# Layer 0 of a four-layer graph network: the edge mask moves from TensorE into the evacuation, and the maximum is subtracted on GpSimd and VectorE

### What is the reference?

```python
def _L0_gnn_ref(xx_anchor, input, adj, weight):
    anchor_adj = jnp.einsum('md,de,ne->mn', xx_anchor, weight, input)
    scores = jnp.where(adj > 0, anchor_adj, NEG_PAD)
    atten = jax.nn.softmax(scores / 0.07, axis=1)
    return atten @ input
...
h = jnp.maximum(_layernorm(x, axis=-1), 0.0)
x = x + _L0_gnn_ref(h, L0_gnn_input, adj, L0_gnn_weight)
```

### What was edited?

The scores matmuls become three per tile; the negated identity and the bf16 mask are gone. ScalarE makes the uint8 edge from the int32 adjacency (Sign). VectorE evacuates: it writes edge - 1 + score to SBUF, where the scores carry a factor of 2^-64 (folded into the weight, taken back in the exponential's scale), so that -1 stands for no edge. The running maximum, now in PSUM, is kept from SBUF. The subtraction goes to GpSimd, and for every fourth pair (in the last block every second) to VectorE; ScalarE first copies the block's maximum from PSUM to SBUF. SBUF holds a ring of 28 pairs, the values run 27 pairs behind the scores, two PSUM pair buffers are left for the scores, and the loops over blocks are unrolled. Three scratch tiles of later layers move into the arena.

```diff
@@ -31,6 +34,11 @@
 GROUPS = TILES // GROUP
 SAVE = 12
 SAVES = TILES // SAVE
+STEPS_A = BLOCKS_A * PAIRS
+HELD = 28
+LAG = HELD - 1
+SUB_LAG = LAG - 2
+CONV_LEAD = 2
...
+        def two_banks(i):
+            return ps[:, i * 512:(i + 2) * 512].rearrange("p (q w) -> p q w", q=2)[:, :, 0:WA]
+        run_max = two_banks(4)
+        def scores(n):
+            return two_banks(2 * (n % 2))
+        def held(n):
+            return S[:, 2 * (n % HELD):2 * (n % HELD) + 2, :]
...
+        def on_dve(n):
+            b, t = n // PAIRS, n % PAIRS
+            return t % 4 == 3 if b < BLOCKS_A - 1 else t % 2 == 1
...
+            for n in range(STEPS_A):
+                b, t = n // PAIRS, n % PAIRS
+                if t == 0:
+                    pool.wait_ge(max_spread, b + 1)
+                if not on_dve(n):
+                    pool.tensor_tensor(held(n), held(n), max_of(b).unsqueeze(1).to_broadcast([P, 2, WA]),
+                                       ALU.subtract).then_inc(sub_done, 1)
...
+            def gen(n):
+                b, t = n // PAIRS, n % PAIRS
                 if t == 0:
                     pe.wait_ge(g_in, 16 * (b + 1))
-                if not isinstance(n, int) or n >= 3:
-                    pe.wait_ge(evac_done, n - 2)
-                if t % 2 == 0:
-                    pe.wait_ge(not_made, b * GROUPS + t // 2 + 1)
...
+                    pe.wait_ge(evac_done, n - 1)
+                g_hi = G[:, (b % 2) * 2 * WA:(b % 2) * 2 * WA + WA]
+                g_lo = G[:, (b % 2) * 2 * WA + WA:(b % 2 + 1) * 2 * WA]
                 for q in range(2):
-                    o = bank(2 * (t % 3) + q, WA)
+                    o = bank(2 * (n % 2) + q, WA)
                     c = slice((2 * t + q) * P, (2 * t + q + 1) * P)
-                    m = (2 * (t % 2) + q) * WA
                     pe.matmul(o, key_hi[:, c], g_hi, start=True, stop=False)
                     pe.matmul(o, key_hi[:, c], g_lo, start=False, stop=False)
-                    pe.matmul(o, key_lo[:, c], g_hi, start=False, stop=False)
-                    mm = pe.matmul(o, negI[:, :], notb[:, (t // 2) % 3, m:m + WA], start=False, stop=True)
+                    mm = pe.matmul(o, key_lo[:, c], g_hi, start=False, stop=True)
                 mm.then_inc(scores_ready, 1)
...
             pe.wait_ge(key_split, 2)
             pe.wait_ge(g_made, BLOCKS_A)
-            for t in range(PAIRS):
-                gen(0, t)
-            row_max_t(0)
-            row_max_b(0)
-            pe.wait_ge(val_in, 16)
-            pe.wait_ge(wx_ready, 1)
-            def step_a(b):
-                gen(b + 1, 0)
-                gen(b + 1, 1)
-                for t in range(PAIRS - 1):
-                    av(b, t)
-                    if t + 2 < PAIRS:
-                        gen(b + 1, t + 2)
-                row_max_t(b + 1)
-                av(b, PAIRS - 1, (0,))
-                row_max_b(b + 1)
-                av(b, PAIRS - 1, (1,))
-            with pe.Fori(0, BLOCKS_A - 2) as b:
-                step_a(b)
-            step_a(BLOCKS_A - 2)
-            for t in range(PAIRS):
-                av(BLOCKS_A - 1, t)
-                if t in (PAIRS - 6, PAIRS - 3, PAIRS - 1):
-                    turn_block(0, (t - PAIRS + 6 + 1) // 3)
+            for n in range(STEPS_A + LAG):
+                if n < STEPS_A:
+                    gen(n)
+                if n % PAIRS == 1 and PAIRS <= n < STEPS_A + PAIRS:
+                    row_max_b(n // PAIRS - 1)
+                if n == LAG:
+                    pe.wait_ge(val_in, 16)
+                    pe.wait_ge(wx_ready, 1)
+                if n >= LAG:
+                    av(n - LAG)
+                if n % PAIRS == 0 and PAIRS <= n < STEPS_A + PAIRS:
+                    row_max_t(n // PAIRS - 1)
...
-            def evac(b, t):
...
-            def save(b, g):
...
-            def exps(b, t):
...
+            def edges(m):
+                c = m // 3
+                act.wait_ge(adj_in[m % 3], 16 * (m // 3 + 1))
+                if m % 3 == 0 and c >= 2:
+                    act.wait_ge(saved[c % 2], 16 * (c // 2))
+                    act.wait_ge(evac_done, (c - 1) * SAVE // 2)
+                act.activation(edge[:, c % 2, (m % 3) * GROUP * WA:(m % 3 + 1) * GROUP * WA], adjb[:, m % 3, :],
+                               ACT.Sign).then_inc(edge_made, 1)
+            def spread_max(b):
+                act.wait_ge(mb_ready, b + 1)
+                if 1 <= b < BLOCKS_A - 1:
+                    act.wait_ge(sub_done, b * (PAIRS - PAIRS // 4))
+                    act.wait_ge(sub_late, b * (PAIRS // 4))
+                act.activation(max_of(b), bank(max_bank(b), WA), ACT.Copy).then_inc(max_spread, 1)
+            def exps(n):
+                if on_dve(n):
+                    act.wait_ge(sub_late, dve_count[n])
+                else:
+                    act.wait_ge(sub_done, pool_count[n])
+                act.activation(held(n), held(n), ACT.Exp, scale=1.0 / (TEMPERATURE * UNIT)).then_inc(exp_done, 1)
+            for m in range(CONV_LEAD):
+                edges(m)
+            for n in range(STEPS_A + LAG):
+                m = n // 2 + CONV_LEAD
+                if n % 2 == 0 and m < BLOCKS_A * GROUPS:
+                    edges(m)
+                if n % PAIRS == 2 and PAIRS <= n < STEPS_A + PAIRS:
+                    spread_max(n // PAIRS - 1)
+                if 0 <= n - LAG + 1 < STEPS_A:
+                    exps(n - LAG + 1)
...
-            def no_edge(b, g):
...
-                    dve.wait_ge(save_made, m - 2)
-                dve.tensor_scalar(notb[:, g % 3, :], adjb[:, g % 3, :], 0, None, ALU.is_le).then_inc(not_made, 1)
...
+            def evac(n):
+                t = n % PAIRS
                 dve.wait_ge(scores_ready, n + 1)
-                src = ps[:, 2 * (t % 3) * 512:(2 * (t % 3) + 2) * 512].rearrange("p (q w) -> p q w", q=2)[:, :, 0:WA]
+                dve.wait_ge(edge_made, n // 2 + 1)
+                if n >= HELD:
+                    dve.wait_ge(av_done, n - HELD + 1)
+                c, k = n // (SAVE // 2), n % (SAVE // 2)
+                dve.scalar_tensor_tensor(
+                    out=held(n), in0=edge[:, c % 2, k * 2 * WA:(k + 1) * 2 * WA].rearrange("p (q w) -> p q w", q=2),
+                    scalar=1.0, in1=scores(n), op0=ALU.subtract, op1=ALU.add).then_inc(evac_done, 1)
+            def keep_max(n):
+                t = n % PAIRS
+                dve.wait_ge(evac_done, n + 1)
                 if t == 0:
-                    dve.tensor_copy(run_max[:, :, :], src).then_inc(max_done, 1)
+                    dve.tensor_copy(run_max, held(n)).then_inc(max_done, 1)
                 else:
                     dve.wait_ge(max_done, n)
-                    dve.tensor_tensor(run_max[:, :, :], run_max[:, :, :], src, ALU.max).then_inc(max_done, 1)
...
                 dve.wait_ge(max_done, (b + 1) * PAIRS)
-                dve.tensor_tensor(part_max[:, :], run_max[:, 0, :], run_max[:, 1, :], ALU.max).then_inc(part_ready, 1)
+                dve.tensor_tensor(part_max, last_max[:, 0, :], last_max[:, 1, :], ALU.max).then_inc(part_ready, 1)
...
                 dve.wait_ge(mT_ready, b + 1)
...
-            def sub(b, t):
-                if t == 0:
-                    dve.wait_ge(mb_ready, b + 1)
-                dve.wait_ge(evac_done, b * PAIRS + t + 1)
-                dve.tensor_tensor(S[:, 2 * t:2 * t + 2, :], S[:, 2 * t:2 * t + 2, :],
-                                  bank(7, WA).unsqueeze(1).to_broadcast([P, 2, WA]), ALU.subtract
-                                  ).then_inc(sub_done, 1)
+            def sub_last(t):
+                n = (BLOCKS_A - 1) * PAIRS + t
+                dve.wait_ge(max_spread, BLOCKS_A)
+                dve.tensor_tensor(held(n), held(n), bank(max_bank(BLOCKS_A - 1), WA).unsqueeze(1).to_broadcast(
+                    [P, 2, WA]), ALU.subtract).then_inc(sub_late, 1)
+            def sub(n):
+                dve.wait_ge(max_spread, n // PAIRS + 1)
+                dve.wait_ge(evac_done, n + 1)
+                dve.tensor_tensor(held(n), held(n), max_of(n // PAIRS).unsqueeze(1).to_broadcast([P, 2, WA]),
+                                  ALU.subtract).then_inc(sub_late, 1)
...
-            def step_a(b):
-                sub(b, 1)
-                keep_max(b + 1, 0)
-                sub(b, 2)
-                keep_max(b + 1, 1)
-                sub(b, 3)
-                sub(b, 4)
-                for t in range(PAIRS):
-                    if t + 5 < PAIRS:
-                        sub(b, t + 5)
-                    if t % 2 == 0:
-                        g = t // 2 + 2
-                        if g < GROUPS:
-                            no_edge(b + 1, g)
-                        elif t < PAIRS - 2 and not (isinstance(b, int) and b == BLOCKS_A - 2):
-                            no_edge(b + 2, g - GROUPS)
-                    if t + 2 < PAIRS:
-                        keep_max(b + 1, t + 2)
-                row_max(b + 1)
-                sub(b + 1, 0)
```

(195 more changed lines are left out.)

26 lines of the change are left out of this document (10 added, 16 removed).

### What does the profiler show before the change?

How to read it: one execution, slowest core, us unless ns; L and a number is a source line. 1 busy time by engine, 2 the same in 40 slices (tenths; PEclk the granted TensorE clock), 3 DMA queues, 4 the chain that set the end, 5 groups by cost and what they waited for, 6 DMA issues and landing times.

```text
span 2880.5 us, 58439 instructions
## 1 busy us (share of the span) xinstructions
PE 2759.6 (96%) x22274; PEld 2593.2 (90%) x22274; DVE 2303.3 (80%) x3259; ACT 1026.2 (36%) x1355; POOL 1.2 (0%) x9
## 2 busy tenths in 40 slices
PE   5899999999999999899999997999999979999999
PEld 3688888888888888799999997999999979999998
DVE  5788888888888888788888886888888868887877
ACT  5777777777777778500001001011111110000000
POOL 0000000000000000000000000000000000000000
PEclk8999999999999999999999998999999989999999
DMA  6644454445444543022222211222221212222222
GB/s 256 234 174 169 184 189 176 169 180 190 178 169 179 189 170 143 2 83 68 67 68 82 67 67 51 67 67 76 74 67 67 67 50 76 74 73 77 67 83 78
DMA packets 69599, 328.88 MB, mean 114 GB/s; under 512 B 6320, under 2 KB 7216, under 8 KB 68784
## 3 DMA queue, kind: packets, MB, share of 16 engines
q1 hardware_dynamic: 69424, 326.26, 31.7%
HBM read 279.84 MB, written 46.40 MB: 113 GB/s over the span
## 4 chain that ended last, share of the span: by engine, by line
PE 93%; DVE 4%; DMA 1%; ACT 1%; issue 1%; SPq 0%; DVEq 0%; ACTq 0%
PE ps L484 54%; PE ps L412 17%; PE ps L384 5%; PE ps L387 5%; PE ps L386 4%; PE ps L385 4%; PE ps L342 1%; PE ps L345 1%; DMA stage<-adj_dram 1%; DVE run_max L820 1%; PE ps L332 1%; PE ps L402 1%; DVE stats L740 0%; ACT arena L590 0%; DVE part_max L824 0%
## 5 line engine op out<-in xcount | busy, mean ns | idle before, releaser
L954 DVE SCALAR_TENSOR_TENSOR arena<-arena,T,key_hi 128x768 f32<-128x768 uint8 (+1 forms) x1152 | 1143.8, 1016 | 270.3 <-PE ps L484 265.9
L484 PE MATMUL ps<-U,arena 128*128 128x129 f32 x9216 | 1036.4, 275 | 18.3 <-DVE arena L954 18.3
L484 PEld LDWEIGHTS ps<-U,arena 128*128 128x128 f32 x9216 | 1034.8, 192 | 21.4 <-issue 11.9
L412 PE MATMUL ps<-U,arena 128*128 128x129 f32 x4608 | 575.9, 275 | 1.7 <-ACT arena L618 1.7
L412 PEld LDWEIGHTS ps<-U,arena 128*128 128x128 f32 x4608 | 565.6, 192 | 1.9 <-ACT arena L618 1.9
L484 PEld LDWEIGHTS ps<-stage,arena 128*128 128x128 f32 x4608 | 518.5, 192 | 13.8 <-issue 8.3
L484 PE MATMUL ps<-stage,arena 128*128 128x129 f32 x4608 | 519.7, 276 | 11.4 <-DVE arena L954 11.4
L820 DVE TENSOR_TENSOR run_max<-run_max,ps 128x768 f32<-128x768 f32 x368 | 350.4, 952 | 165.1 <-PE ps L387 156.8
L605 ACT ACTIVATE arena<-ps 128x768 f32<-128x768 f32 x384 | 309.8, 807 | 214.9 <-PE ps L412 196.3
L833 DVE TENSOR_TENSOR arena<-arena,ps 128x768 f32<-128x768 f32 x384 | 359.5, 947 | 17.1 <-PE ps L402 17.1
L384 PE MATMUL ps<-G,key_hi 128*128 (+1 forms) x768 | 349.5, 455 | 10.6 <-ACT arena L605 7.1
(11 more groups left out here) (107 smaller groups left out, 926.9 us busy)
## 6 DMA issues: line engine op xcount, KB each, us to landing
stage<-adj_dram SPq DMA_DIRECT2D x192, 768.0 KB, 5.8
key_hi<-mask_scr SPq DMA_DIRECT2D x96, 1152.0 KB, 5.6
mask_scr<-stage SPq DMA_DIRECT2D x64, 576.0 KB, 3.1
G<-g_scr SPq DMA_DIRECT2D x14, 384.0 KB, 3.7
X<-x_dram SPq DMA_DIRECT2D x4, 768.0 KB, 9.3
arena<-keys_dram SPq DMA_DIRECT2D x1, 3072.0 KB, 17.2
g_scr<-key_lo SPq DMA_DIRECT2D x8, 384.0 KB, 2.8
U<-values_dram SPq DMA_DIRECT2D x1, 3072.0 KB, 15.8
```

Of the source, the lines that this page charges most:

```text
L412: mm = pe.matmul(bank(6, 512)[:, c * E:(c + 1) * E], S[:, 2 * t + q, c * P:(c + 1) * P], U0[:, 2 * t + q, :], start=(t == 0 and q == 0 and ...
L484: mm = pe.matmul(bank(2 * s + c // 3, 512)[:, (c % 3) * E:(c % 3 + 1) * E], pring[:, j % RING, c * P:(c + 1) * P], U_of[l][:, j, :], start ...
L954: dve.scalar_tensor_tensor(out=pring[:, j % RING, :].rearrange(two, h=2), in0=R[:, ds(q * WG, WG)].rearrange(two, h=2), scalar=T[:, j:j + ...
```

### What were the times without the change?

| what | value |
| --- | --- |
| device time, median of 3 runs | 2886.01 us (2885.55 to 2888.45) |
| span of the profiled execution | 2880.5 us |
| TensorE busy, whole span | 2759.6 us (96%) |
| VectorE busy, whole span | 2303.3 us (80%) |
| ScalarE busy, whole span | 1026.2 us (36%) |
| GpSimd busy, whole span | 1.2 us |
| 260 to 1500 us: TensorE, VectorE, ScalarE busy | 1219.92, 1010.43, 749.57 us of 1240 |
| DMA, whole span | 328.88 MB, 114 GB/s |

### Faster or slower?

The kernel now needs 4.4% less time.

The kernel took 2761.16 us (median of 4 runs, 2760.84 to 2764.17), 0.9564 of the time before, 95% interval [0.9551, 0.9578]: 126 us less than the 2887.23 us of before (median of 4 runs, one more than in the table ahead of the prediction). The prediction was 2788 us, 2735 to 2850.

The account below looks back on a forecast made before the run. TensorE was taken to bound layer 0. Overlapped pairs at 2.53 us instead of 2.83 save about 116 us, fill and drain give 18 back: net some 98 us, so 2788 us, range 2735 to 2850.

Parts of the forecast that it names:

- TensorE bounds layer 0: Layer 0: TensorE sets the pace, one pair's scores and another's values recurring every 2.75 us; VectorE mostly waits for it.
- A mask matmul costs 0.17 us, two per pair 0.34 us: Layer 0 scores: dropping two mask matmuls per pair, 0.17 us each, leaves TensorE near 2.41 us.
- VectorE comes out nearly level, about 2.4 us per pair: VectorE in layer 0: evacuation 1.02, maximum 0.95, quarter subtraction 0.24, together 2.2 us, plus about 0.2 of waits and block ends.
- The late maximum at block starts: Block starts in layer 0: with engines nearly level, jitter or a late maximum shows; no separate size given.
- 2.53 us per overlapped pair: Layer 0 overlap: 357 pairs of 2.53 us after, against 360 of 2.83 us before, save about 116 us.
- The fill and the drain: Layer 0's start and end: fill about 54 us instead of some 40, drain three pairs longer; 18 us back.
- GpSimd's subtraction is hidden: GpSimd in layer 0: eighteen subtractions in 24 pairs leave 3.4 us each, 3.6 times VectorE's 0.95; within that, hidden.
- GpSimd and VectorE hold each other up: Layer 0, strongest way to slower: 3.9 us per GpSimd subtraction, pair 2.93 us, kernel about 2940 us; slower overall 0.09.
- VectorE gives up three of four subtractions: VectorE's load in layer 0: it also drops making the mask, takes the evacuation, and keeps a quarter subtraction, 0.24 us.

### Why was the prediction right, and 27 us too high?

The main cause of the gain is TensorE's two mask matmuls per pair. With the whole change in place and two matmuls of zeros of that shape put back, the kernel took 2876.5 us (one run), 115 us more than the 2761.2 us after the change, and its overlapped pair (one pair's scores with another's values) 2.81 us, as before the change. Taking the mask matmuls out of the old kernel, and doing nothing else, gave 102 of the 126 us. The other 20 or so come with the rest of the change: in the old order of work the pair fell to 2.52 us and not to 2.49, with TensorE waiting at times for the evacuation and the mask.

- *TensorE bounds layer 0.* Right, before and after. The two matmuls put back lengthen the pair by 0.33 us; taken out of the old kernel they shorten it by 0.29 us.
- *A mask matmul costs 0.17 us, two per pair 0.34 us.* Right in size: the distance between two starts gave the cost, while the listed duration of such a matmul (0.34 us) is twice it, as consecutive matmuls overlap. Inside a block the pair fell from 2.75 to 2.39 us.
- *VectorE comes out nearly level, about 2.4 us per pair.* Too dear: it was busy 753 of 834 us in mid layer 0, 2.24 us for each pair of 2.49. The evacuation takes 0.949 us, not the 1.02 of the uint8 operation in the later layers, and no wait stands between evacuation and maximum that a pair would notice; the quarter of a subtraction is dearer, 0.33 us and not 0.24. The late maximum at block starts did show: TensorE's weight loads waited 14.2 of 834 us for it. While scores run alone VectorE does a pair in 1.86 us; the timeline after the change:

```profile
86.93 0.97 DVE L822 TENSOR_TENSOR ps<-ps,arena 128x768 f32<-128x768 f32 x1
87.81 0.94 DVE L811 SCALAR_TENSOR_TENSOR arena<-stage,ps 128x768 f32<-128x768 uint8 x1
88.79 0.97 DVE L822 TENSOR_TENSOR ps<-ps,arena 128x768 f32<-128x768 f32 x1
89.66 0.94 DVE L811 SCALAR_TENSOR_TENSOR arena<-stage,ps 128x768 f32<-128x768 uint8 x1
```

- *2.53 us per overlapped pair.* It was 2.49, against 2.81 and not 2.83 before (the 24 pairs of values behind the last scores took 40.7 us, 1.7 each and not the 1.4 of the sum): 360 x 2.814 less 357 x 2.485 is 126 us where 116 were forecast, 10 us of the error.
- *The fill and the drain (scores alone at the start, values alone at the end) give 18 us back.* This term was mis-sized: the fill took 56.3 us after (27 pairs, forecast 54) but 56.9 us before, not 40, so that it gave nothing back; the drain gave 1.7 us. The forecast rested the 40 us on no row; the first scores matmul of before starts at 62.7 us and its first values at 119.6. This is the larger part of the error, some 17 us. In that stretch of the old kernel VectorE waited 11.2 us for the adjacency's transfers; what else made it long was not separated.
- *GpSimd's subtraction is hidden.* Right: 1.95 us on average, 18 of them 35 us of a block's 60. The Trainium skill (GPSIMD Engine Reference, Performance versus the Vector engine) has GpSimd at about half of VectorE's speed in an addition of two tensors; where VectorE subtracted nothing GpSimd's subtraction took 1.81 to 1.93 us, and VectorE's alone took 0.95, so the trace agrees.
- *GpSimd and VectorE hold each other up.* This was named as the way to a slower kernel, at about 2940 us (its own terms, 0.40 us more for each of 357 pairs than in the 2788 us, give 2931). It happens and is small. With every subtraction on GpSimd the kernel took 2740.3 us, about 20 us less than after the change, with TensorE waiting for nothing in mid layer 0.
- *VectorE gives up three of four subtractions.* This was only a term of the sum, but the gain hangs on it. With every subtraction on VectorE the kernel took 2879.3 us (one run), 5 us less than the kernel before beside it: VectorE was busy 816 of 834 us and set the pace. That holds now that VectorE evacuates; in the old kernel, where ScalarE does, VectorE kept every subtraction and the missing matmuls still gave 102 us. By itself all the rest of the change is worth little: with the matmuls of zeros in place it took 2876.5 us, 8 us less than before beside it.
- What VectorE's quarter costs is not only one place in its queue. When its last subtraction of a block was put behind the reduction that TensorE waits for, the kernel took 2766.6 us and the wait moved to the exponential; when that pair went to GpSimd the kernel took 2755.9 us, 0.9557 of before against 0.9564, which are not apart. How the rest divides stays open.

### What carries over to other kernels?

Price a matmul that is to go by the distance of two starts in the timeline, and check by putting one of zeros in its place: if the time comes back, TensorE sets the pace. Price the start and the end of a stage from rows too; here the old kernel's start, put at 40 us without a row where it took 56.9, made most of the error. Work that is moved off the engine next to the bottleneck gains little itself, but decides how much of the bottleneck's relief is seen; ask for every engine's load per step at the new pace. Split a job between two engines only as far as the load demands: where GpSimd could do all 24 subtractions within a block, VectorE's six cost 18 to 21 us over the whole kernel.

### What did the hardware show beside that?

VectorE's subtraction with both operands in SBUF took 0.948 us on average with GpSimd idle, and 0.946 to 2.436 us (mean 1.33) in the kernel where GpSimd subtracts too; GpSimd's took 1.810 to 1.932 us where VectorE subtracted nothing in blocks 0 to 14, and up to 2.588 us where it did. The lines after the change, and GpSimd's in the kernel with every subtraction on it:

```profile
L843 DVE TENSOR_TENSOR arena<-arena,max_all x90: 946/1221/2436, 122.9 to 1008.7; 128x768 f32<-128x768 f32 x90
L346 POOL TENSOR_TENSOR arena<-arena,max_all x270: 1812/1833/2588, 115.5 to 986.9; 128x768 f32<-128x768 f32 x135
...
L346 POOL TENSOR_TENSOR arena<-arena,max_all x360: 1810/1843/1932, 115.5 to 977.6; 128x768 f32<-128x768 f32 x180
```

VectorE's operations with one operand in PSUM were not held up: evacuation and maximum stayed at 0.95 and 0.97 us in all of these runs, and in the last block its subtraction with the maximum in PSUM took 0.944 to 0.954 us beside GpSimd's of 1.819 to 1.845 us. The Trainium skill (SBUF — State Buffer, SBUF: two separate sides) has the two engines share a port pair that one instruction holds to its end, for VectorE where both inputs lie in SBUF; the traces agree, the longest VectorE subtraction being 1.49 us over its own time after the change, and 1.67 us (2.615 us in all) where the last pair went to GpSimd, less than one GpSimd subtraction.

Among ScalarE's 192 Sign and 384 Exp operations of layer 0 stood one table load (1.28 us), ahead of the first exponential; after it they alternated without another.
